# Four buffers and an earlier place for an expert's split down weights, and a normalised row written by ScalarE

## The diff under test

The down part gets four buffers: experts 0 and 1 of a turn of four keep the places in `w_hi` and `w_lo`, 2 and 3 get new ones (`wd_more`, over space that earlier stages used). ScalarE's copy of it has no wait for a down product any more and is issued after the silu; VectorE's subtraction is issued directly after the second gate/up part, ahead of the low halves of rows and hidden values. In the neighbour stage VectorE computes the scale and the offset (one column), and ScalarE writes the row.

```diff
+            wd_more = [[more_down.enter_context(nc.sbuf_tensor(f"wd_more_{part}{b}", [P, FC * D], F32R)) for b in range(2)]
+                       for part in ("hi", "lo")]
...
+        down_w = [[w[s][:, WG:WCOL] if s < 2 else more[s - 2][:, :] for s in range(U)] for w, more in zip((w_hi, w_lo), wd_more)]
...
-                three_passes(4 * h + 3, [x[h] for x in ht], [w_hi[s % 2], w_lo[s % 2]], FC, WG).then_inc(e_y[h], 1)
+                three_passes(4 * h + 3, [x[h] for x in ht], [w[s] for w in down_w], FC).then_inc(e_y[h], 1)
...
+            def write_t(w):
+                act.wait_ge(s_nm, w + 1)
+                if w:
+                    act.wait_ge(s_tst, w * 16)
+                    act.wait_ge(s_tT, w)
+                A.activation(tw[:, :], xs[:, w, :], ACT.Identity, scale=st2[:, 10:11], bias=st2[:, 12:13]).then_inc(s_t, 1)
...
                 root(w, 1)
+                write_t(w)
                 count_part(w + 2, 1)
                 keep_t(w)
...
+            def down_high(s):
+                A.activation(down_w[0][s], wbuf[s][:, WG:WCOL], ACT.Copy).then_inc(e_wh, 1)
...
                     with act.If(r[U + s] > r[U + s - 1]):
                         e_silu(1, r[U + s])
+                    if not (last and s == U - 1):
+                        down_high(s1)
                     if not (first and s == 0):
...
                         h_high(1, r[U + s])
-                    if not (last and s == U - 1):
-                        w_high(e + 1, s1, i + 1 + (s + 1) // U, 2, before)
...
+                if w:
+                    dve.wait_ge(s_t, w)
                 norm(st2, xrow, 2 * w + 3)
-                if w:
-                    dve.wait_ge(s_tst, w * 16)
-                    dve.wait_ge(s_tT, w)
-                V.tensor_scalar(tw[:, :], xrow, st2[:, 6:7], st2[:, 10:11], ALU.subtract, ALU.mult).then_inc(s_t, 1)
+                V.scalar_tensor_tensor(out=st2[:, 12:13], in0=st2[:, 6:7], scalar=-1.0, in1=st2[:, 10:11],
+                                       op0=ALU.mult, op1=ALU.mult).then_inc(s_nm, 1)
...
+            def down_low(e, s):
+                dve.wait_ge(e_wh, 3 * e + 3)
+                V.tensor_tensor(down_w[1][s], wbuf[s][:, WG:WCOL], down_w[0][s].bitcast(F32), ALU.subtract).then_inc(e_wd, 1)
...
                     if not (last and s == U - 1):
-                        w_low(e + 1, s1, 1)
+                        gate_up_low(e + 1, s1, 1)
+                        down_low(e + 1, s1)
                     if not (last and s >= U - 2):
...
                         h_low(1, r[U + s])
-                    if not (last and s == U - 1):
-                        w_low(e + 1, s1, 2)
```

More of the change, by code:

```diff
@@ L236, in gnn_moe @@
             sg, hsh = (chosen.enter_context(nc.sbuf_tensor(n, [P, D], F32)) for n in ("sg", "hsh"))
+        with ExitStack() as more_down:
+            wd_more = [[more_down.enter_context(nc.sbuf_tensor(f"wd_more_{part}{b}", [P, FC * D], F32R)) for b in range(2)]
+                       for part in ("hi", "lo")]
         sb("halves_space", [P, 3 * NT * P], F32)
@@ L341, in gnn_moe @@
         s_ag, s_h = sem("neigh_summed"), sem("neigh_added")
+        s_nm = sem("t_scale_known")
         s_t, s_tst = sem("t_ready"), sem("t_stored")
@@ L787, in rows_T, with three_passes @@
                 m.then_inc(e_xT[h], 1)
-            def three_passes(bank, a, b, chunks, column):
+            def three_passes(bank, a, b, chunks):
                 for c in range(chunks):
                     for p, (i, j) in enumerate(((0, 0), (0, 1), (1, 0))):
-                        m = T.matmul(ps[:, bank, :], a[i][:, c, :], b[j][:, column + c * D:column + (c + 1) * D],
+                        m = T.matmul(ps[:, bank, :], a[i][:, c, :], b[j][:, c * D:(c + 1) * D],
                                      start=(c == 0 and p == 0), stop=(c == chunks - 1 and p == 2))
@@ L799, in gate_up @@
                 pe.wait_ge(e_h[h], n)
-                three_passes(4 * h + 1, [x[h][s % 2] for x in xt], [w_hi[s % 2], w_lo[s % 2]], DC, 0).then_inc(e_gu[h], 1)
+                three_passes(4 * h + 1, [x[h][s % 2] for x in xt], [w_hi[s % 2], w_lo[s % 2]], DC).then_inc(e_gu[h], 1)
             def hid_T(h, n):
@@ L997, in _ @@
             root(NT - 2, 1)
+            write_t(NT - 2)
             keep_t(NT - 2)
@@ L1040, in _ @@
             root(NT - 1, 1)
+            write_t(NT - 1)
             keep_t(NT - 1)
@@ L1060, in _, with gate_up_high @@
                     A.activation(flat(ex6[:, :, :]), flat(ex6[:, :, :]), ACT.Exp).then_inc(s_exp, 1)
-            def w_high(e, s, n, part, r):
+            def gate_up_high(e, s, n, part, r):
                 if part == 0:
@@ L1066, in w_high @@
                 if r is not None:
-                    used = e_y if part == 2 else e_gu
-                    act.wait_ge(used[0], e)
-                    act.wait_ge(used[1], r + 1)
+                    act.wait_ge(e_gu[0], e)
+                    act.wait_ge(e_gu[1], r + 1)
                 cols = slice(part * WPART, (part + 1) * WPART)
                 A.activation(w_hi[s % 2][:, cols], wbuf[s][:, cols], ACT.Copy).then_inc(e_wh, 1)
+            def down_high(s):
+                A.activation(down_w[0][s], wbuf[s][:, WG:WCOL], ACT.Copy).then_inc(e_wh, 1)
             def x_high(h, s, n, gu):
@@ L1110, in expert_body @@
                     for part in range(2):
-                        w_high(0, 0, 1, part, None)
+                        gate_up_high(0, 0, 1, part, None)
                     hidden_T(NT - 1)
                     base(NT - 2)
-                    w_high(0, 0, 1, 2, None)
+                    down_high(0)
                     act.wait_ge(s_bst, 16 * (NT - 2))
@@ L1132, in expert_body @@
                         for part in range(2):
-                            w_high(e + 1, s1, i + 1 + (s + 1) // U, part, before)
+                            gate_up_high(e + 1, s1, i + 1 + (s + 1) // U, part, before)
                     ranks.next(s)
@@ L1610, in _, with gate_up_low @@
                     dve.sem_inc(q[h], 1)
-            def w_low(e, s, part):
+            def gate_up_low(e, s, part):
                 dve.wait_ge(e_wh, 3 * e + part + 1)
@@ L1615, in w_low @@
                 V.tensor_tensor(w_lo[s % 2][:, cols], wbuf[s][:, cols], w_hi[s % 2][:, cols].bitcast(F32), ALU.subtract
-                                ).then_inc(e_wd if part == 2 else e_wl, 1)
+                                ).then_inc(e_wl, 1)
+            def down_low(e, s):
+                dve.wait_ge(e_wh, 3 * e + 3)
+                V.tensor_tensor(down_w[1][s], wbuf[s][:, WG:WCOL], down_w[0][s].bitcast(F32), ALU.subtract).then_inc(e_wd, 1)
             def x_low(h, e, s, n, scaled):
@@ L1640, in expert_body @@
                     for part in range(2):
-                        w_low(0, 0, part)
+                        gate_up_low(0, 0, part)
                     hidden_low(NT - 1)
-                    w_low(0, 0, 2)
+                    down_low(0, 0)
                     for s in range(2):
@@ L1653, in expert_body @@
                     if not (last and s == U - 1):
-                        w_low(e + 1, s1, 0)
+                        gate_up_low(e + 1, s1, 0)
                     ranks.next(s)
```

## The program it belongs to

```python
x = x + gnn(layernorm(x), src, dst, deg, W_self, W_neigh, bias, gamma, beta)   # ends in layernorm * gamma + beta
t = layernorm(x)                       # rows of the router, the shared expert and the experts
probs = softmax(t @ router_w.T + bias); topk_p, topk_i = top_k(probs, 6)
shared = (silu(t @ sg.T) * (t @ su.T)) @ sd.T / 2
# rows grouped by expert, at most 234 to one
expert_out = (silu(rows @ w_gate[e].T) * (rows @ w_up[e].T)) @ w_down[e].T     # 512 -> 256 -> 512
x = x + shared + segment_sum(gate * expert_out, token)
```

## The kernel as it stood

| what | before |
|---|---|
| median of 3 runs | 808.63 us |
| the profiled execution, its own time | 809.35 us |
| its span in the profile | 807.6 us |
| busy, share of the span: PE, DVE, ACT, POOL | 90%, 77%, 68%, 37% |
| PE busy in 500 to 580 us (expert loop), of 80 us | 77.01 us |
| DMA share in that window | 0.94 |
| PE busy in 105 to 210 us (neighbour stage), of 105 us | 95.92 us |

### Its profile

How to read it: one execution, slowest core, us unless ns; L and a number is a source line. 1 busy time by engine, 2 the same in 40 slices (tenths; PEclk the granted TensorE clock), 3 DMA queues, 4 the chain that set the end, 5 groups by cost and what they waited for, 6 DMA issues and landing times.

```text
span 807.6 us, 15345 instructions
## 1 busy us (share of the span) xinstructions
PE 726.7 (90%) x3559; PEld 577.1 (71%) x3560; DVE 621.1 (77%) x1354; ACT 550.7 (68%) x978; POOL 298.2 (37%) x207
## 2 busy tenths in 40 slices
PE   2599989988999999999999999999999999999960
PEld 1266657877777777777778888777888778888740
DVE  6999996888888884778787766978866886877820
ACT  7889964555446675678776766877867876877730
POOL 2000000000000003266676856767565666756330
PEclk9999999999999999999999999999999999999995
DMA  8000029111136003589999998999889998999536
GB/s 294 1 1 2 1 38 242 60 53 53 53 128 264 28 27 91 196 248 336 331 351 295 299 282 224 275 296 371 288 237 248 291 358 260 280 294 293 146 40 130
DMA packets 56291, 155.50 MB, mean 193 GB/s; under 512 B 12943, under 2 KB 13071, under 8 KB 55408
## 3 DMA queue, kind: packets, MB, share of 16 engines
q1 hardware_dynamic: 34224, 117.94, 40.0%
q0 software_dynamic: 22016, 37.00, 22.5%
HBM read 141.39 MB, written 35.10 MB: 219 GB/s over the span
## 4 chain that ended last, share of the span: by engine, by line
PE 53%; issue 19%; DVE 13%; DMA 6%; ACT 3%; DVEq 1%; POOL 1%; POOLq 0%; ACTq 0%
PE ps L793 37%; PE ps L613 10%; DMA xs<-beta 4%; DVE w_lo L1615 3%; PE ps L786 3%; DMA xn<-t_rows,tokidx 2%; PE ps L806 2%; DVE st L1386 1%; ACT w_hi L1072 1%; PE ps L661 1%; DVE xs L1413 1%; DVE zone L1410 1%; DVEq L102 1%; PE ps L601 1%; DVE zone L1406 1%
## 5 line engine op out<-in xcount | busy, mean ns | idle before, releaser
L1615 DVE TENSOR_TENSOR w_lo<-wbufs,w_hi 128x1024 fp32r<-128x1024 f32 x192 | 229.1, 1220 | 6.2 <-ACT w_hi L1072 2.3
L487 POOL DMA_INDIRECT xn<-t_rows,tokidx x91 | 132.8, 1459 | 253.8 <-DVE tokidx L1556 197.0
L1072 ACT ACTIVATE w_hi<-wbufs 128x1024 fp32r<-128x1024 f32 x192 | 190.4, 1075 | 2.3 <-PE ps L613 1.7
L793 PE MATMUL ps<-w_hi,xt_hi 128*128 128x512 f32 x364 | 148.5, 408 | 11.0 <-DVE w_lo L1615 10.3
L793 PE MATMUL ps<-w_hi,xt_lo 128*128 128x512 f32 x364 | 142.3, 391 | 0.0
L793 PE MATMUL ps<-w_lo,xt_hi 128*128 128x512 f32 x364 | 142.2, 391 | 0.0
L491 POOL DMA_INDIRECT out<-t_t,tokidx x49 | 86.8, 1771 | 66.0 <-ACT t_t L1093 42.3
L1093 ACT ACTIVATE t_t<-ps,kept 128x512 f32<-128x512 f32 x91 | 62.6, 688 | 64.8 <-PE ps L793 64.3
L1621 DVE TENSOR_TENSOR xt_lo<-ps,xt_hi 128x512 fp32r<-128x512 f32 x91 | 62.0, 688 | 54.2 <-ACT xt_hi L1077 54.0
L491 POOL DMA_INDIRECT odd_sums<-t_t,tokidx x42 | 71.6, 1704 | 58.7 <-issue 43.3
L793 PEld LDWEIGHTS ps<-w_hi,xt_hi 128*128 128x128 f32 x364 | 68.4, 188 | 29.7 <-DVE w_lo L1615 13.5
(11 more groups left out here) (236 smaller groups left out, 1334.6 us busy)
## 6 DMA issues: line engine op xcount, KB each, us to landing
wbufs<-expert_w SPq DMA_DIRECT2D x64, 1536.0 KB, 10.4
xs<-beta POOLq DMA_DIRECT2D x1, 2560.0 KB, 28.9
t_rows<-zone SPq DMA_DIRECT2D x10, 256.0 KB, 2.0
out<-xs SPq DMA_DIRECT2D x10, 256.0 KB, 2.4
odd_sums<-xs SPq DMA_DIRECT2D x10, 256.0 KB, 2.0
out<-odd_sums POOLq DMA_DIRECT2D x1, 2560.0 KB, 15.3
xs<-x SPq DMA_DIRECT2D x1, 2304.0 KB
zone<-shared_gu SPq DMA_DIRECT2D x1, 2048.0 KB, 12.8
```

Of the source, the lines that this page charges most:

```text
L487: g.indirect_dma_start(gx[h][e % U], None, t_dram, listed(e, h), bounds_check=N - 1, oob_is_err=False).then_inc(done, 16)
L793: m = T.matmul(ps[:, bank, :], a[i][:, c, :], b[j][:, column + c * D:column + (c + 1) * D], start=(c == 0 and p == 0), stop=(c == chunks - ...
L1072: A.activation(w_hi[s % 2][:, cols], wbuf[s][:, cols], ACT.Copy).then_inc(e_wh, 1)
L1615: V.tensor_tensor(w_lo[s % 2][:, cols], wbuf[s][:, cols], w_hi[s % 2][:, cols].bitcast(F32), ALU.subtract).then_inc(e_wd if part == 2 else ...
```

## On the chip

Faster: a run takes 1.4% less time than it did.

The changed kernel takes 797.41 us (median of four runs, 795.85 to 799.01) against 808.68 us of the kernel before, run on the same chip (807.75 to 809.69). The ratio is 0.9859, 95% interval 0.9845 to 0.9872: 11 us faster. The profile of before, 809.35 us, lies above that kernel's median, so this pair shows some 2 us more than the medians do.

The account below looks back on a forecast made before the run. TensorE, nearly always busy, was taken to bound the expert loop, held up by VectorE's weight subtraction; VectorE carries the neighbour stage. 808.6 - 7 (loop) - 3 (neighbour stage) = 798.6 us, range 791 to 806.

Parts of the forecast that it names:

- The hole: Expert loop: the moved 1.22 us subtraction falls into waits of about its size, ScalarE's 62.6 us and VectorE's 52.0 us.
- The size in the loop, 7 us: Expert loop: about 7 of TensorE's 10.3 us idle ahead of the first gate/up product would be saved.
- that wait goes: End of the expert body: four buffers end ScalarE's copy's wait for the previous expert's down product; no separate size.
- The way to slower, 815 us: Expert loop: low halves 1.22 us later; half waited in 27 experts loses 16 us against 10 gained; slower: chance 0.07.
- The neighbour stage, 3 us: Neighbour stage: row write to ScalarE saves 0.45 us in about eight tiles, 3.6 us, 3 kept for ScalarE's later write.

## Review

### Why the prediction was right

The forecast was 798.6 us, 791 to 806; measured are 797.41 us. The main cause is that the split of the down weights left the stretch that ends in the next expert's gate/up weights and went into holes where ScalarE and VectorE stood idle: VectorE's gate/up subtraction held TensorE up for 10.3 us before and for 2.6 us after.

- **The hole.** I said that the 1.22 us subtraction falls into a wait of about its own size. It does: VectorE's waits ahead of the low halves of rows went from 52.0 to 21.5 us, ScalarE's ahead of the scaling from 62.6 to 18.5 us, and neither engine got less to do (in the loop VectorE has 549 instructions and 345.71 us busy before, 344.36 us after; ScalarE has 546, and 336.11 and 340.56 us).
- **The size in the loop, 7 us.** With the loop's part alone the kernel took 800.12 us, 8.7 us less (interval 7.5 to 10.0). I took part of the 10.3 us of idle time as the whole that could be won. In the profiles of before and after TensorE's idle time in the loop fell by 7.9 us, but the loop by 10.9 us: its busy time for the same 2154 matmuls fell too, by 2.9 us, as interruptions cost more than their gaps (last section). The profile of the loop's part alone has a smaller share of this, 6.4 us of idle time and 1.2 us of busy time, with 2.4 us lost to one late gather of rows, so how the gain divides into the two is not firm.
- **What the buffers do.** I said that two buffers made the copy wait for the down product and that with four "that wait goes". At the old place the wait cost nothing: four buffers with copy and subtraction left at the end of the body took 808.26 us against 808.58 us. What put the split at the end was the order of the body, and four buffers allow another: with copy and subtraction early and two buffers, where ScalarE stands ahead of the copy until the down product is done, the kernel took 817.62 us.
- **Which engine's move matters.** With four buffers and ScalarE's copy alone moved, 805.96 us; with VectorE's subtraction moved as well, 800.12 us. The larger step is VectorE's. That it needs ScalarE's is shown with two buffers only: with the subtraction early and the copy late, behind the scaling of rows, the kernel took 827.97 us.
- **The way to slower, 815 us.** It was that the low halves, now behind one more subtraction, come late for TensorE. After the change TensorE has no measurable stop ahead of the down product in the loop. The mechanism is real, though: in the kernel with the late copy VectorE waited 93.1 us for that copy in all, the low halves came late behind it, and TensorE stood 19.6 us ahead of the first down product (1.1 us before). The price in the prediction, 16 us, was of the right order. What decided was whether the copy was done when VectorE came to its subtraction; that the piece, 1.22 us, was a little larger than the wait of 1.08 us did no harm.
- **The neighbour stage, 3 us.** VectorE carries this stage tile by tile, and I let its 0.55 us row write go to ScalarE and one operation on a column stay. With the row write alone moved the kernel took 2.3 us less (interval 1.3 to 3.2). The profiles are closer: from the stage's first norm to the loop's first product it is 183.72 us before and 181.78 us after, 1.94 us less. The term was priced too high in three places. A tile wins 0.38 us and not 0.45: VectorE's next operation had begun 0.46 us into the path, not 0.55, and the one-column operation still takes 0.08 us of it. (I took 0.1 us for it from 1.50 us of small steps; these are six and a root, 0.2 us each, so the 0.1 did not follow from them and came out right by luck.) ScalarE's write takes 0.81 us, not the 0.63 us of its plain copy: at the last tile on the path VectorE is 2.15 us ahead at the tile's start, but TensorE's transposes, which need the written row, start at 214.38 us against 216.08 us, only 1.70 us ahead. And the write delays ScalarE's next copy of neighbour counts, which once delays the square root behind it: at the second tile VectorE waits 0.85 us for the root in place of 0.27 us.

The 0.81 us could have been priced. The Trainium skill, page "ScalarE: Activation LUTs", section "What ACT_TABLE_LOAD costs", gives an activation 186 ns plus 0.833 ns for each element, and some 93 ns more for each scale or bias that comes from a column. As an estimate from that page, 512 elements with both are 799 ns, and without either 613 ns. The trace agrees with both (0.81 us for the write, 0.63 us for the plain copy).

The two errors, 7 for about 8.7 us and 3 for about 2.3 us, point opposite ways; that the sum came out closer than its terms is luck.

### What to carry to other kernels

Read the holes of the engines beside the bottleneck before asking for less work: a piece of 1.22 us moved into a wait of 1.08 us was worth about 1% here, with not one instruction fewer. A second pair of buffers was worth nothing where its wait had already been paid by the instruction ahead; where the piece was to go ahead of that instruction, it was the difference between a gain of 1.1% and a loss of 1.2%. VectorE works in order and passes a wait on: put early, a subtraction whose copy came late delayed all that stood behind it, and the kernel lost up to 2.4%.

### What the hardware showed that I had not expected

An interruption of TensorE costs more than the gap that the profile calls idle. Timeline of the kernel after, TensorE, at one stop:

```profile
329.76 0.50 PE L798 MATMUL ps<-w_hi,xt_hi 128*128 128x512 f32 x1 [0.69 <-DVE w_lo L1632]
330.10 0.40 PE L798 MATMUL ps<-w_lo,xt_hi 128*128 128x512 f32 x1
```

and at the same change from transposes to products without a stop:

```profile
503.18 0.38 PE L811 MATMUL ps<-ident,hh 128*128 128x128 f32 x2
503.31 0.48 PE L798 MATMUL ps<-w_hi,xt_hi 128*128 128x512 f32 x1
503.63 0.40 PE L798 MATMUL ps<-w_lo,xt_hi 128*128 128x512 f32 x1
```

Without a stop the first product starts 0.25 us before the transposes ahead of it end (503.56 us), and the second follows it 0.32 us later. A stop loses that overlap, and the second product follows 0.34 us later. That makes about 0.27 us on top of the gap, as an estimate from these rows. The profile puts 23 stops into the loop before and 12 after: 11 x 0.27 = 3.0 us; its busy time fell by 2.93 us. The other kernels bear this out in part. Two buffers with the copy behind the scaling have 46 stops and 443.43 us busy, 6.7 us more than before, where the estimate gives 6.2 us. But the loop's part alone has 10 stops and 435.48 us, only 1.2 us less than before, where it gives 3.5 us; why stays open. The Trainium skill, page "Perfetto Trace Analysis", opening note, calls matmul busy time a bad metric for how close a kernel is to its roofline, because matmuls are pipelined. The trace agrees: the products overlap, and the same 2154 matmuls are 436.70 us busy in one loop and 433.77 us in the other.
